# Two transformer blocks: MLP up-projections from two parts for two batches, a first table of its own, and other orders in the attention steps

### What does this kernel compute?

```python
# block 0
h = _ada_ln(x, t, n1_w, n1_b)                 # scale, shift = t @ W + b
x = _attn(h, h, q1, k1, v1, o1_w, o1_b, 16) + x
h = _ada_ln(x, t, n2_w, n2_b)
x = _attn(h, context, q2, k2, v2, o2_w, o2_b, 16) + x
h = _ada_ln(x, t, n3_w, n3_b)
p = h @ ff_w1 + ff_b1; a, gate = split(p, 2)
x = (a * gelu(gate)) @ ff_w2 + ff_b2 + x
# block 1: the same with rotary q and k and a normalised context; its MLP:
x = gelu(ffn_in @ ff_w1 + ff_b1) @ ff_w2 + ff_b2 + x
```

### What was edited?

- MLP: the up-projection takes high and low parts of `w1` and of h, three products each, for two batches at once (256 columns); one step does the upper or the lower half of the hidden rows of a pair. GELU and gate run on 256 columns; GpSimd makes the low part of h; the down-projection lags two steps. `w1` is split in the last step of the attention stage ahead.
- Start: the table of the first norm is made alone, of loads that come first; the other tables follow in the first step. Twelve and two transposes of the identity are added on TensorE.
- Lead-in of a stage: two batches are turned and projected before the next two.
- Rotary steps: the sum of product 1 moves from GpSimd to VectorE; bias goes ahead of the normalisation on GpSimd; scores, exponentials and copies of v are ordered anew. The weights of attention 4 are split in stage 3.
- Plain steps: VectorE copies the first half of v and key group 3, ScalarE both halves of o and group 2.

```diff
+                load("L0_xcond_n1_b", ld_n1_b)
                 sp.dma_start(cond[:, :], t["cond_1024"]).then_inc(ld_cond, DMA_INC)
-                for n in ADA + tuple(ada_cols):
-                    load(n, ld_cond)
+                sp.dma_start(x[:, 0:2, :], x_in[:, 0:2, :]).then_inc(ld_x0, DMA_INC)
+                load(ADA[0], ld_n1)
+                sp.dma_start(x[:, 2:few, :], x_in[:, 2:few, :]).then_inc(ld_x4, DMA_INC)
+                for n in ADA[1:]:
+                    load(n, ld_ada)
...
@@ GpSimd, rotary_step @@
                     if before:
+                        bias(*before)
                         norm(*before, 1)
-                        bias(*before)
                     spread(*now)
                     sums(*now, 0)
-                    sums(*now, 1)
                     norm(*now, 0)
                     sums(*now, 2)
                     lower(*now)
...
@@ GpSimd, mlp @@
                 def step(b, slot):
-                    add_bias(st, b)
+                    if off(st, b, 3):
+                        input_lower(*off(st, b, 3), (slot + 3) % SLOTS)
+                    if off(st, b, 0):
+                        add_bias(st, b)
...
 @@ ScalarE @@
+            def ff_part_hi(mst, st):
+
+                cols = mst["w1"].shape[1]
+                act.wait_ge(ld_w[mst["s"]], DMA_INC * len(load_order[mst["s"]]))
+                act.wait_ge(qk_ready, (st["kfirst"] + NB) * QK)
+                act.activation(w_part[mst["place"]]["q", "hi"][:, 0:cols], mst["w1"][:, :], ACT.Copy).then_inc(f_hi_done, 1)
...
-                last = act.activation(hT[:, par, :], bank[t_bank][:, 0:N], ACT.Identity, bias=shift, scale=scale)
-                if st["kind"] == "attn":
-                    last = act.activation(h_part["hi"][:, slot, :], bank[t_bank][:, 0:N], ACT.Identity, bias=shift,
-                                          scale=scale)
+                act.activation(hT[:, par, :], bank[t_bank][:, 0:N], ACT.Identity, bias=shift, scale=scale)
+                last = act.activation(h_part["hi"][:, slot, :], bank[t_bank][:, 0:N], ACT.Identity, bias=shift,
+                                      scale=scale)
...
                 def rotary_step(b, slot):
                     now = (st, b, slot)
+                    before = earlier(*now, 1)
+                    if before:
+                        values(*before, 1)
                     turned(*now, 0)
                     turned(*now, 1)
                     exp(*now, 0)
                     turned(*now, 2)
+                    values(*now, 0)
                     turned(*now, 3)
-                    values(*now, 0)
                     exp(*now, 1)
+                    exp(*now, 2)
                     attended(*now, 0)
-                    exp(*now, 2)
                     exp(*now, 3)
                     feed(*now)
-                    values(*now, 1)
+                    weights(*now)
...
+                    for k in range(2):
+                        i = 2 * half + k
+                        col = FT + i if st["gated"] else i
+                        last = act.activation((gate if st["gated"] else hidT)[:, i, slot:slot + 2, :],
+                                              bank[half][:, 2 * N * k:2 * N * (k + 1)].rearrange("p (s n) -> p s n", s=2),
+                                              ACT.Gelu, bias=st["b1"][:, col:col + 1])
...
 @@ VectorE @@
+            def first_table():
+
+                dve.wait_ge(ld_n1_b, DMA_INC)
+                dve.wait_ge(n1_ready, 1)
+                bias = BCOL["L0_xcond_n1_b"]
+                dve.tensor_scalar(scale_tab[:, 0, :], bank[2][:, 0:NB], bias[:, 0:1], 1.0, ALU.add, ALU.add)
+                dve.tensor_scalar(shift_tab[:, 0, :], bank[2][:, NB:2 * NB], bias[:, 1:2], None, ALU.add).then_inc(n1_done, 1)
...
+            def ff_part_lo(mst):
+                cols = mst["w1"].shape[1]
+                dve.wait_ge(f_hi_done, 1 if mst["gated"] else 2)
+                hi, lo = (w_part[mst["place"]]["q", part][:, 0:cols] for part in ("hi", "lo"))
+                dve.tensor_tensor(lo, mst["w1"][:, :], hi.bitcast(F32), ALU.subtract).then_inc(f_lo_done, 1)
...
+            def copy_v(st, b, par, half, src_bank):
+                nk, kfirst = st["nk"], st["kfirst"]
+                dve.wait_ge(v_ready, b * 2 + (kfirst * 2 + half + 1))
+                wait(dve, o_ready, b * 2 + (kfirst - 1) * 2)
+                dve.tensor_copy(v[0:nk, par, BANK * half:BANK * (half + 1)],
+                                bank[src_bank][0:nk, :]).then_inc(v_copied[half], 1)
...
@@ VectorE, rotary_step @@
                     products(*now, 2)
                     attended(*now, 1)
+                    sums(*now, 1)
                     products(*now, 3)
                     sums(*now, 3)
+                    weights(*now)
...
@@ TensorE @@
+            for _ in range(WARM[0]):
+                pe.transpose(bank[7][:, 0:P], ident[:, :], ident[:, :])
...
@@ TensorE, rotary_step @@
                     scored(*now, 0)
+                    turned(*now, 1)
                     scored(*now, 1)
-                    turned(*now, 1)
...
-                def up(b, par):
-                    pe.wait_ge(h_ready, b + (first + 1))
...
-                        for i in range(FT):
-                            col = (half * FT + i) * P
-                            last = pe.matmul(bank[bk + par][:, i * N:(i + 1) * N], st["w1"][:, col:col + P],
-                                             hT[:, par, :], start=True, stop=True)
-                        last.then_inc(ready, 1)
+                def up(b, slot, half):
+
+                    right = {part: h_part[part][:, slot:slot + 2, :].rearrange("d s n -> d (s n)") for part in ("hi", "lo")}
+                    if not half:
+                        pe.wait_ge(parts_ready, b + (first + 2))
+                    for lin in range(1 + st["gated"]):
+                        wait(pe, hid_ready if lin else gelu_done, b + (kfirst - 1 + half))
+                        for k in range(2):
+                            col = ((FT if st["gated"] and not lin else 0) + 2 * half + k) * P
+                            left = {part: w_part[st["place"]]["q", part][:, col:col + P] for part in ("hi", "lo")}
+                            last = product(bank[2 * lin + half][:, 2 * N * k:2 * N * (k + 1)], left, right)
+                        last.then_inc(f_lin_ready if lin else f_gate_ready, 1)
```

More of the change, by code:

```diff
@@ L24 @@
 FLEX = 4
+WARM = (12, 2)
+ATTEND_LAG = 1
 OUT_LAG = 1
@@ L250, in parts_at, with ff_parts_at @@
             return None
+        def ff_parts_at(st, b):
+            return stages[st["s"] + 1] if isinstance(b, int) and b == NB - 1 and st["s"] in (1, 4) else None
         def flex(st, slot, name):
@@ L263, in emptied @@
             if name in ("O0", "O1"):
-                return off(st, b, -1) and (o_copied[i], b + k0)
+                return off(st, b, -ATTEND_LAG) and (o_copied[i], b + (k0 + 1 - ATTEND_LAG))
             if name == "OUT":
@@ L412, in normalize, with lo_of_values @@
                 pool.tensor_tensor(pg, pg, r, ALU.mult).then_inc(p_ready, 1)
+            def lo_of_values():
+                rows = stages[0]["raw"]["v"].shape[0]
+                pool.wait_ge(hi_done, 3)
+                pool.wait_ge(lo_done, 2)
+                hi, lo = (w_part[stages[0]["place"]]["v", part][0:rows, :] for part in ("hi", "lo"))
+                pool.tensor_tensor(lo, raw_w(stages[0], "v")[0:rows, :], hi.bitcast(F32), ALU.subtract).then_inc(lo_done, 1)
             def input_lower(st, b, slot):
@@ L433, in attention @@
             def attention(st):
[L434 to L437, removed]
                 if not st["prev"]:
-                    for b in range(SLOTS):
+                    if st["s"] == 0:
+                        for b in range(2):
+                            input_inv_std(b)
+                    for b in range(2):
                         input_lower(st, b, b)
+                    if st["s"] == 0:
+                        for b in range(2, SLOTS + 1):
+                            input_inv_std(b)
+                        lo_of_values()
+                    if not st["rot"]:
+                        for b in range(2, SLOTS):
+                            input_lower(st, b, b)
                     if st["rot"]:
@@ L444, in attention @@
                                 rotated(st, st, e, e % 2, e - e % 2, i)
+                            if not e:
+                                for b in range(2, SLOTS):
+                                    input_lower(st, b, b)
                     if st["fore"]:
                         input_lower(st, SLOTS, 0)
+                pool.wait_ge(ld_w[st["s"]], DMA_INC * len(load_order[st["s"]]))
                 def bias(st, b, slot):
@@ L609, in attention @@
                     if st["s"] == 0:
-                        for i, m in enumerate("qkv"):
+                        for m in "qk":
```

(134 more changed lines are left out.)

168 lines of the change are left out of this document (97 added, 71 removed).

### Where does the old version spend its time?

How to read it: one execution, slowest core, us unless ns; L and a number is a source line. 1 busy time by engine, 2 the same in 40 slices (tenths; PEclk the granted TensorE clock), 3 DMA queues, 4 the chain that set the end, 5 groups by cost and what they waited for, 6 DMA issues and landing times. The chain is left out here.

```text
span 3544.3 us, 119687 instructions
## 1 busy us (share of the span) xinstructions
PE 3469.9 (98%) x39445; PEld 3194.6 (90%) x39445; DVE 2839.0 (80%) x7006; ACT 2787.0 (79%) x11281; POOL 2028.7 (57%) x2121
## 2 busy tenths in 40 slices
PE   7999999999999999999989999999999999999999
PEld 6999999999999999989978889898888888888889
DVE  6777777786666666677889999999999999999942
ACT  5878878888888888875568888888888888888877
POOL 3444444444444444443367777777777777777732
PEclk9999999999999999999999999999999999999999
DMA  6000000000000000000000000000000000000001
GB/s 145 0 0 0 0 0 0 0 18 2 0 0 0 0 0 0 0 24 0 11 9 0 0 0 0 0 0 0 1 2 0 0 0 0 0 0 0 1 15 34
DMA packets 33096, 23.16 MB, mean 7 GB/s; under 512 B 13087, under 2 KB 29535, under 8 KB 32991
## 3 DMA queue, kind: packets, MB, share of 16 engines
q1 hardware_dynamic: 32991, 21.81, 2.5%
HBM read 17.61 MB, written 4.19 MB: 6 GB/s over the span
## 5 line engine op out<-in xcount | busy, mean ns | idle before, releaser
L587 ACT ACTIVATE probs<-bank,neg_max 128x128 f32<-128x128 f32 (+1 forms) x4096 | 1438.3, 379 | 112.6 <-DVE neg_max L837 106.6
L412 POOL TENSOR_TENSOR probs<-probs,inv_sum 128x1024 f32<-128x1024 f32 (+1 forms) x512 | 943.4, 1843 | 766.6 <-DVE inv_sum L844 766.6
L587 ACT ACTIVATION_READ_ACCUMULATOR probs<-bank,neg_max 128x1 f32 x4096 | 912.9, 223 | 0.0
L837 DVE TENSOR_REDUCE neg_max<-bank 128x4 f32<-128x512 f32 (+1 forms) x1024 | 654.0, 659 | 31.0 <-PE bank L1129 17.3
L878 DVE TENSOR_TENSOR rot_mul<-bank,turns 128x512 f32<-128x512 f32 (+1 forms) x1024 | 644.8, 670 | 3.9 <-PE bank L1086 3.4
L596 ACT ACTIVATE probsT<-bank 120x512 f32<-120x512 f32 (+1 forms) x640 | 372.5, 609 | 279.1 <-PE bank L1139 278.9
L1139 PE MATMUL bank<-ident,probs 128*128 128x128 f32 (+1 forms) x4096 | 586.4, 276 | 3.9 <-POOL probs L412 1.6
L430 POOL TENSOR_TENSOR qT<-rot_mul 128x512 f32<-128x512 f32 x256 | 329.3, 1286 | 406.7 <-DVE rot_mul L878 406.7
L1152 PE MATMUL bank<-probsT,v 128*64 128x128 f32 (+1 forms) x8192 | 504.1, 276 | 4.6 <-ACT probsT L596 4.1
L1162 PEld LDWEIGHTS bank<-w_o,oT 128*128 128x128 f32 x4096 | 487.0, 192 | 20.8 <-DVE oT L859 2.9
L1162 PE MATMUL bank<-w_o,oT 128*128 128x128 f32 x4096 | 499.5, 275 | 1.8 <-DVE oT L859 0.9
(11 more groups left out here) (112 smaller groups left out, 7256.8 us busy)
## 6 DMA issues: line engine op xcount, KB each, us to landing
out<-x_all SPq DMA_DIRECT2D x64, 64.0 KB, 1.5
ctx_all<-in_ctx SPq DMA_DIRECT2D x1, 2880.0 KB, 35.1
rot_mul<-in_L_xcond_q SPq DMA_DIRECT2D x2, 512.0 KB, 6.1
w_o<-in_L_xcond_o_w SPq DMA_DIRECT2D x2, 512.0 KB, 13.2
rot_mul<-in_L_xcond_sa_wkv SPq DMA_DIRECT2D x2, 512.0 KB, 4.2
w<-in_L_xcond_ff_w SPq DMA_DIRECT2D x3, 256.0 KB, 4.4
rot_mul<-in_L_xcond_ca_wkv SPq DMA_DIRECT2D x2, 384.0 KB, 4.5
x_all<-in_x SPq DMA_DIRECT2D x1, 512.0 KB, 4.0
```

The source lines that it names most:

```text
L412: pool.tensor_tensor(pg, pg, r, ALU.mult).then_inc(p_ready, 1)
L587: last = act.activation(probs[:, c_, k, 0:nk], bank[c_][:, k * nk:(k + 1) * nk], ACT.Exp, bias=neg_max[:, par, h:h + 1], accum_out=row_sum ...
L837: dve.tensor_reduce(neg_max[:, par, HC * c_:HC * c_ + HC], bank[c_][:, 0:HC * st["nk"]].rearrange("p (h j) -> p h j", h=HC), AX_X, ALU.max ...
```

### How fast was the old version?

| what | us |
|---|---|
| time, median of 3 (3546.16 to 3547.53) | 3546.41 |
| the profiled execution, its own time | 3546.39 |
| span of its profile | 3544.3 |
| TensorE (PE) busy | 3469.9 |
| VectorE (DVE) busy | 2839.0 |
| ScalarE (ACT) busy | 2787.0 |
| GpSimd (POOL) busy | 2028.7 |

### What happened to the run time?

The kernel now needs 0.89% more time.

The kernel after the change takes 3578.86 us (median of 4, 3576.81 to 3580.16) against 3546.97 us before: ratio 1.0089, interval 1.0071 to 1.0106. It is slower by 31.9 us where 54 us less was forecast. The profiled execution took 3579.64 us, its span is 3577.5 us.

The account below looks back on a forecast made before the run. The prediction took TensorE to set the pace in both MLP stages and to be nearly full in the rotary ones. Gains of 22 + 14 + 9 + 1 + 8 = 54 us led from 3546.97 to 3492 us, range 3460 to 3530.

Parts of the forecast that it names:

- the one on the rotary stages: Rotary attention: GpSimd loses one sum, so its normalisation starts earlier; VectorE takes on some 0.7 us; 8 us gained in 128 steps.
- The reading behind it: Rotary stages: a tiny VectorE addition takes 1.7 us, long after its operands are ready, because it waits for GpSimd's normalisation.
- the strongest way to the other side: Rotary stages: VectorE's extra sum, held up by GpSimd, becomes the limit; 64 us lost, about 3564 us; chance of slower 0.08.
- The gated MLP: Gated MLP stage, paced by TensorE at 2.79 us a batch: some 0.35 us off each of 64 batches, 22 us.
- the step's twelve products: Gated MLP up-projection: 256-column projections start 0.12 us apart, 24 serve two batches in 2.9 us, 1.44 us a batch.
- The last MLP: Last stage: from 2.1 us a batch to 1.9, with ScalarE getting the second copy of h; 14 us gained.
- The start: Kernel start: with the first table alone, the first projection moves from 26.55 to near 16 us; 9 us after later loads.
- The lead-ins: Ahead of the rotary stages: the shorter lead-in may give 3 us.
- the split of the MLP weights: End of a stage: splitting the MLP's weights there costs 2 us.
- The plain attention stages: Plain attention stages: nothing expected from the change.

### Why was the prediction wrong?

The main cause of the slowdown is the place of VectorE's centring in the rotary steps (a `tensor_scalar` on 128 numbers per partition that prepares the next batch's input). The change put it ahead of the fourth row maximum, some 0.4 us into a sum that GpSimd runs, and it is held until that sum ends: 0.94 and 0.97 us on average in the two stages instead of 0.34 and 0.41, and never under 0.93. Moved alone in the kernel before, this line costs 65.5 us (3612.5 against 3546.9 us). Put back alone in the changed kernel, it returns 41.9 us; all orders of VectorE, GpSimd and ScalarE put back in the rotary steps return 51.3 (3536.9 and 3527.6 against 3578.9 us).

The step of the prediction that failed is the one on the rotary stages. It said that GpSimd loses one sum, that its normalisation then starts earlier, and that 8 us are gained in 128 steps; the two stages took 61.9 us more. The reading behind it, that a tiny addition of VectorE takes 1.7 us because it waits for GpSimd's normalisation (of the probabilities), was sound: in the steps of attention 4 read from both kernels it ends within 0.1 us of that normalisation, and beside an idle GpSimd it took 0.16 us. But the same hold was not looked for at other operations of VectorE that the new order would bring beside a GpSimd instruction, and the moved centring was left out of the prediction altogether. The gain failed too. In the step read from the changed kernel GpSimd's stretch that sets free the next tiny addition lost a sum of 1.29 us, but got a wait of 0.70 us for ScalarE and a bias of 0.45 us in its place, and stayed at 7.2 us. VectorE paid 0.83 us for the sum, where 0.7 had been counted.

That the hold, and not the order alone, is what costs was tried by moving the centring still earlier, to where GpSimd is idle. It then took 0.33 us, and the kernel 3559.8 us. Attention 3 fell from 12.81 to 12.63 us a step, as with the centring put back (12.64): there the early place costs nothing without the hold. Attention 4 fell only from 13.22 to 13.10 us, with GpSimd waiting 1.13 us for ScalarE instead of 0.70; there the hold and the place are not parted.

The prediction also named the strongest way to the other side: the moved sum, held up by GpSimd, makes VectorE the limit of the rotary stages and costs 64 us, for a time of 3564 us. The size came near the 61.9 us by luck, as the cause was another. The sum moved alone in the kernel before makes it 3557.2 us, 10 us slower. Back on GpSimd in the changed kernel it returns only 9 us, and VectorE then idles about 1 us a step waiting for scores. VectorE's busy share of 97% in the changed kernel (582.35 of 600 us) was no proof of a limit by work: part of it is waiting that is counted as busy.

The page "SBUF — State Buffer" of the Trainium skill, section "Who interferes with whom", says that a VectorE `tensor_scalar` in its two-port mode, or a `tensor_tensor` with both inputs in SBUF beside a GpSimd instruction that reads SBUF, contends with GpSimd for a port pair, and that whoever issues first keeps the other out for the whole instruction. The trace agrees: in the changed kernel the centring ends 0.08 us and the tiny addition 0.02 us behind GpSimd's instruction, while the rotary products, which read one input from PSUM, keep their 1.2 to 1.3 us for two whether GpSimd works or not. Which mode the centring ran in no row shows.

The other terms of the sum, in the order of the prediction:

- The gated MLP was to give 22 us and gave 13.8: the pace went from 2.82 to 2.64 us a batch, not to 2.44. The term that was mis-sized is the step's twelve products: they took 1.50 us in half of the steps, 1.63 in a quarter and 2.1 in a quarter, instead of 1.44, and the down-projection 0.9 to 1.0. In the longest, TensorE waits 0.4 us for VectorE's product with the gate, a wait that the prediction put at nothing. The direction held, and TensorE stayed busy for 96.2 of 100 us.
- The last MLP was to give 14 us and gave 11.3, from 2.00 to 1.83 us; a batch had been sized at 2.1 us before, 0.1 too much, since the 100 us in which records were counted begin 12 us ahead of the stage's first up-projection.
- The start was to give 9 us and gave 11.4; the first projection was expected near 16 us and came at 14.29 instead of 26.55 us.
- The lead-ins were to give 3 us and the split of the MLP weights to cost 2; the passages between stages took 7.0 us more in all, the one ahead of the first rotary stage 2.6.
- The plain attention stages did not change, as said: 0.7 us more of 1533.

What stays open: in attention 4 the step is 12.66 to 12.68 us before, with the sum alone moved, with the centring put back and with the orders of the three engines back. What limit these four share was not isolated. Of the 61.9 us, 43.4 go when the centring is put back and 5.0 more with the other orders; 13.5 stay. Some 10 of these come in the few steps at the end of each stage in which weights are split now, but no kernel without the splits was run.

### What carries over to other kernels?

When pieces are put in another order on VectorE, look in the timeline at what GpSimd runs at each new place, and keep operations like these two, a `tensor_scalar` or `tensor_tensor` that reads SBUF alone, out of it; one line moved up by one place cost 65.5 us here. Follow the loop of two engines through the step before counting on idle time: 0.64 us of idle time on VectorE did not take in a delay of 0.56 us, since it lay behind the part of the loop that GpSimd waits for. A small operation that is long in the groups by line (1.7 us for two numbers per partition, 0.16 elsewhere in the same kernel) was a wait here, and a sign of what else may be held.

### What was not expected of the hardware?

Waiting for GpSimd is booked as the length of VectorE's own instruction, so that an engine that is held and one that is full of work look the same in the busy share. The centring lasts 0.33 us beside an idle GpSimd, 0.41 us at the end of a GpSimd sum and 0.96 us when it starts 0.41 us into it. The idle time printed ahead of the held centring is zero in the groups by line.
